# A fourth PSUM bank in the rotations of the Q/K projection and of the attention scores

## The diff under test

The Q and K projections (`proj_group`) and the scores (`emit_scores`) rotate over four PSUM banks, with bank 7 as the fourth, in place of three. In the projection the bank goes by the number of the output chunk `oc` (0 to 7), in Q and in K alike; in the scores it goes by a running count.

```diff
-    pbanks = [BK[0], BK[1], BK[2]]
+    pbanks = [BK[0], BK[1], BK[2], BK[7]]
...
         for oc in range(HC):
-            bank = pbanks[oc % 3]
+            bank = pbanks[oc % 4]
...
-    sc_banks = [BK[0], BK[1], BK[2]]
+    sc_banks = [BK[0], BK[1], BK[2], BK[7]]
...
         for ks in range(ks0, ks1):
-            bank = sc_banks[gsub[0] % 3]
+            bank = sc_banks[gsub[0] % 4]
             gsub[0] += 1
```

## The computation

```python
def attn(x, W_qkv, W_out):                       # 4 sequences of 4096 tokens, H = 1024
    y = jnp.einsum('bsh,oh->bso', x, W_qkv).reshape(*x.shape, 3)
    q, k, v = (y[..., 0], y[..., 1], y[..., 2])
    scores = jnp.einsum('bqh,bkh->bqk', q, k) * scale
    ctx = jnp.einsum('bqk,bkh->bqh', softmax(scores), v)
    return jnp.einsum('bsh,oh->bso', ctx, W_out)

def ffn(x, router_w, w1, b1, w2, b2):            # F = 4096
    probs = softmax(x @ router_w)                # 8 experts, top 2, renormalised
    out = gelu(x @ w1 + b1) @ w2 + b2
    return out * sum(combine)

x = x + layernorm(attn(layernorm(x), W_qkv, W_out))
x = x + layernorm(ffn(layernorm(x), router_w, w1, b1, w2, b2))
```

## Baseline

| what | value |
|---|---|
| time, median of 3 runs | 1801.01 us (1797.0 to 1806.89) |
| profiled execution, its time | 1806.89 us |
| profiled execution, span of the slowest core (core 1) | 1805.3 us |
| TensorE busy (PE) | 1450.5 us, 80% of the span |
| VectorE busy (DVE) | 487.0 us, 27% |
| ScalarE busy (ACT) | 612.5 us, 34% |
| share of PE in the chain that ended last | 71% |
| mean granted TensorE clock, core 1 | 0.902 |

### Profiler output for the unedited kernel

The page is one execution under the profiler, slowest core; times in us unless marked ns, Lnnn a source line. Parts: engine busy times, 40 slices in busy tenths (PEclk is TensorE's granted clock), DMA queues, the critical chain, the costliest instruction groups (busy, mean ns, idle before and its releaser), DMA issues.

```text
span 1805.3 us, 19511 instructions; the slowest of 8 cores (1786.5 to 1805.3 us)
## 1 busy us (share of the span) xinstructions
PE 1450.5 (80%) x6816; PEld 650.9 (36%) x6816; DVE 487.0 (27%) x1006; ACT 612.5 (34%) x1261; POOL 170.8 (9%) x149
## 2 busy tenths in 40 slices
PE   0478787877788888888888888864898898798896
PEld 0233333333333333444433334422343343343342
DVE  0232332344243333333333333322201201201100
ACT  0532023331032333333333333344354354354334
POOL 1000000000000000000000000211013013012003
PEclk9998899998898888888888888886898899998898
DMA  9322012110130111011111011969603003002002
GB/s 138 62 34 47 24 24 47 24 24 1 22 66 7 30 30 30 30 30 30 30 30 30 30 30 30 121 124 169 99 24 94 0 24 93 1 24 71 1 1 82
DMA packets 51616, 81.54 MB, mean 45 GB/s; under 512 B 19648, under 2 KB 27840, under 8 KB 51520
## 3 DMA queue, kind: packets, MB, share of 16 engines
q0 software_dynamic: 27280, 50.35, 16.4%
q1 hardware_dynamic: 24240, 29.94, 5.3%
HBM read 97.08 MB, written 20.97 MB: 65 GB/s over the span
## 4 chain that ended last, share of the span: by engine, by line
PE 71%; DVE 10%; issue 7%; DMA 5%; ACT 4%; POOL 1%; DVEq 0%; ACTq 0%; POOLq 0%; SPq 0%
PE pAll L185 36%; PE pAll L160 32%; PE pAll L216 3%; DMA xgb<-xo 2%; DMA qs<-qstage 2%; DVE ptb L771 2%; DVE vt L511 2%; DVE xfg L454 2%; DVE m L698 1%; ACT diagb L751 1%; DVE qstage L482 1%; DMA x2lt<-x2s 1%; ACT pbuf L709 1%; POOL eot L1218 1%; PE pAll L1082 1%
## 5 line engine op out<-in xcount | busy, mean ns | idle before, releaser
L160 PE MATMUL pAll<-kf,qtile 128*128 128x512 bf16 x1024 | 253.9, 406 | 15.7 <-ACT pbuf L709 7.3
L160 PE MATMUL pAll<-x2f,w1b 128*128 128x512 bf16 x1024 | 241.1, 400 | 25.7 <-ACT h1g L1183 20.6
L185 PE MATMUL pAll<-vt,ptb 128*128 128x512 bf16 x1024 | 226.5, 382 | 0.9 <-DVE ptb L771 0.9
L185 PE MATMUL pAll<-w2b,h1g 128*128 128x512 bf16 x1024 | 221.7, 379 | 4.1 <-ACT h1g L1183 4.1
L698 DVE TENSOR_REDUCE m<-pAll 128x1 f32<-128x512 f32 x128 | 88.5, 691 | 328.5 <-PE pAll L160 326.5
L709 ACT ACTIVATE pbuf<-pAll,nb 128x512 bf16<-128x512 f32 x128 | 87.4, 683 | 243.0 <-DVE nb L703 243.0
L160 PEld LDWEIGHTS pAll<-x2f,w1b 128*128 128x128 bf16 x1024 | 103.7, 102 | 160.6 <-issue 52.9
L160 PEld LDWEIGHTS pAll<-kf,qtile 128*128 128x128 bf16 x1024 | 104.8, 104 | 154.2 <-issue 53.9
L185 PEld LDWEIGHTS pAll<-vt,ptb 128*128 128x128 bf16 x1024 | 100.7, 98 | 124.0 <-issue 5.1
L185 PEld LDWEIGHTS pAll<-w2b,h1g 128*128 128x128 bf16 x1024 | 99.9, 98 | 125.9 <-issue 6.0
L185 PE MATMUL pAll<-wvb,xfg 128*128 128x512 bf16 x512 | 115.7, 379 | 35.4 <-DVE vt L511 35.4
(11 more groups left out here) (110 smaller groups left out, 1146.3 us busy)
## 6 DMA issues: line engine op xcount, KB each, us to landing
xrt<-xo POOLq DMA_DIRECT2D x16, 512.0 KB, 5.5
x2s<-x2t SPq DMA_DIRECT2D x16, 512.0 KB, 3.2
w1b<-w POOLq DMA_DIRECT2D x8, 1024.0 KB, 31.1
w2b<-w POOLq DMA_DIRECT2D x4, 2048.0 KB, 43.6
x2rt<-x2s SPq DMA_DIRECT2D x16, 512.0 KB, 4.1
y<-yt SPq DMA_DIRECT2D x16, 512.0 KB, 2.9
xgb<-xo POOLq DMA_DIRECT2D x16, 256.0 KB, 8.1
qs<-qstage POOLq DMA_DIRECT2D x16, 256.0 KB, 3.4
```

The costliest lines, as they stand in the source:

```text
L160: return e.matmul(o(), l(), r(), start=st, stop=sp)
L185: return e.matmul(o(), l(), r(), start=st, stop=sp)
```

## Measured

New time over old: 0.9852, so faster.

| | before | after |
|---|---|---|
| time, median | 1800.66 us (12 runs) | 1772.8 us (11 runs) |
| ratio, 95% interval | | 0.9852 (0.983 to 0.9873) |
| profiled execution, its time | 1806.89 us | 1770.96 us |
| stage A, mean of 8 cores | 414.9 us | 395.5 us |
| stage B, mean of 8 cores | 719.1 us | 711.0 us |

What follows compares the result with a forecast made beforehand. TensorE was taken to set the pace where the change acts, waiting for banks to be read. Gains of 13.8 + 7.3 + 2 = 23 us on its path gave 1801 to 1778 us; predicted 1779 us, range 1766 to 1792.

Steps and rivals of the forecast that it cites:

- K groups that run ahead in the Q phases: Q/K projection: two K groups run before the seventh Q chunk's eviction, 3.4 us in each of four phases, 13.8 us.
- waits of the attention scores: Attention scores: the fourth group of a tile no longer waits 0.53 us for the exponentials; 14 waits go, 7.3 us.
- waits of the K groups: K projection: evictions held up by the layer-norm statistics cost 2.8 us of waits, of which 2 us were counted as gain.
- the full-level 0.215 us: K projection: time per matmul used to value the two groups run ahead, 2 x 8 x 0.215 = 3.4 us a phase.
- I count all: Transposes behind the scores: their 2.48 us wait for VectorE moves up too, so the full 7.3 us counts.
- The rival: Whole kernel: denser TensorE granted less clock, 0.902 to 0.887, costs 24 us and leaves 1801 us; same 0.11, slower 0.02.

## Looking back

### Why the prediction was right

The forecast was 1779 us (range 1766 to 1792) as a sum of three terms: 13.8 us for K groups that run ahead in the Q phases, 7.3 us for waits of the attention scores, 2 us for waits of the K groups. The measured 1772.8 us lies in it, 27.9 us below before. The direction and the main mechanism were right; one term left out a part, one came out near its size by luck, and one did not exist. That the sum of 23 us is as near to 27.9 as it is owes something to errors that cancel.

**Main cause: the K projection starts behind an earlier eviction.** The prediction said that with four banks K's first group takes a bank that is evicted one pair earlier, so two K groups run ahead of the wait that the store of Q's staging buffer sets. The trace shows just that: the waits for these evictions fell from 18.6 to 5.3 us (means of the cores), 13.3 us against the 13.8 us forecast, and stage A (norm, transposes and the Q, K and V projections) shrank from 414.9 to 395.5 us. Two kernels show that the order decides whether a bank helps: with four banks, but K's first group put on the bank of the seventh Q chunk, Q ran without a wait and stage A still took 411 to 418 us; with the old three banks, but K's first group put on a bank that is evicted a pair earlier, it shrank by 11 to 13 us, as one K group ran ahead in place of two. The rest needs the added bank too. Part of the 19.4 us is the state of the stores in the one profiled execution before: two of its cores, whose Q stores landed late, took 421.9 us, and the other six a mean of 412.6 us, which leaves 17 us of gain by these six.

**Mis-sized in the same term: the clock.** The prediction valued the K matmuls at the full-level 0.215 us and left the clock alone in its sum. Each of the first four token groups has a K phase, 64 matmuls behind its Q projection. Behind a wait of 2.3 to 3.4 us the four K phases of the profiled core had been granted 0.83 to 0.90 and were busy for 64.9 us; in the changed kernel three of the four ran at 1.00 and one at 0.91, and they were busy for 58.3 us. The means of the eight cores are 62.0 and 57.0 us: 5.0 us, which with the 13.3 us of waits makes 18.3 of the 19.4 us by which stage A shrank. With four banks and K on the late bank, behind a wait of 4.2 us, 64 K matmuls took 15.7 us; with four banks and K on the early one they were busy for 14.1 us. That the wait brings the lower clock is what these kernels suggest, not a fixed rule: before the change, 5 of 32 K phases ran at 1.00 behind waits of 2.5 to 4.0 us.

**Near in size by luck, wrong in mechanism: the scores.** The prediction counted all 14 waits for the exponentials, 7.3 us, because the transposes behind them would move up too. The waits did go, the transposes did move up, and stage B shrank by 8.1 us. But an attention tile (128 queries, from its output projection to the next) settles at 44.37 us in both kernels: the scores and transposes became 0.89 us shorter, and the next two score groups 0.88 us longer. In both kernels a stretch of 6.83 us at the half level (1.2 GHz) begins around the transposes, counted from the start of the tile's output projection after 17.16 us before and after 18.04 us now; so it lies more on these score groups (mean granted clock 0.62, before 0.74) and less on the transposes, which wait for VectorE anyway (0.81, before 0.69). Why it begins 0.88 us later in the tile stays open. Ten steady tiles together gained 0.2 us. The step that failed is "I count all": the time came from the first four tiles (4.2 us), the last tile and the output projection behind it (2.5 us) and the start of the stage (1.2 us, within the spread of the cores). A kernel with the fourth bank in the scores alone shows the same steady tile, so it does not come from stage A. Why the first tiles gain and the later ones settle at the old length was not tried. By the means of the eight cores the first three periods took 41.19, 43.12 and 43.95 us, where before they took 43.21, 44.45 and 44.68 us. The short ones are those at a higher clock, and some cores had short ones before too. Core 6 of the changed kernel (start:end, length, busy time and instructions of PE, PEld, DVE, ACT and POOL, granted clock, DMA share, GB/s), which took 41.54, 43.20 and 44.71 us for the same three before:

```profile
520.67:562.70 42.03, 37.20 (x181) 17.36 (x186) 14.06 (x32) 10.58 (x27) 0.00 (x0) 0.92 0.00 1
562.70:603.99 41.29, 35.35 (x181) 17.01 (x185) 15.41 (x33) 14.76 (x38) 2.92 (x2) 0.96 0.11 32
603.99:646.80 42.81, 37.10 (x180) 17.39 (x185) 15.40 (x33) 14.76 (x38) 2.90 (x2) 0.92 0.11 32
```

The Trainium skill's page "TensorE: Matmul & The Clock Gate", section "A second HAM failure mode: psum-queue depth-cycling", tells of a matmul kernel that rotates through PSUM banks, idles briefly between its groups and so swings between the two clock levels, at a cost in throughput. The trace agrees with the swing (0.62 to 1.00 within one tile) and adds that a bank more did not stop it here, where another wait of the tile, 2.48 us for VectorE, remained.

**A term that did not exist.** 2 us were counted for K groups said to be held up by layer-norm statistics. Those waits are 2.8 us before and after. They stand ahead of K's first group in three groups that have no Q phase, and the timeline of the kernel before shows what they are:

```profile
326.35 0.69 DVE L454 CAST xfg<-pAll 128x512 bf16<-128x512 f32 x1 [0.24 <-PE pAll L216]
326.96 0.16 DVE L400 TENSOR_SCALAR m<-sm 128x4 f32<-128x4 f32 x1
...
327.19 3.15 PE L160 MATMUL pAll<-xfg,wkb 128*128 128x512 bf16 x7 [0.94 <-DVE m L400]
```

By the kernel's code K waits for its last transposed input (`xfg`, done at 327.04) and not for the statistics; the small statistics instruction behind it on VectorE merely ended last before K started at 327.19. A further bank did not change it.

**The rival** was that a denser TensorE is granted less clock and nothing is gained. Over the whole kernel the opposite happened: the granted clock rose by 0.010 on the profiled cores (by 0.0065 in the median of the eight) and TensorE was busy for 14.5 us less. Within the steady attention tile nothing was gained, as the rival says, but not by less clock: its mean granted clock is 0.88 in both kernels, and its half-level time only falls on more work.

### What to carry to other kernels

Where one buffer rotation serves two loops, look up which eviction the second loop's first group must wait for: starting it on a bank read early was worth 11 to 13 us here without an added bank, and an added bank started in the wrong place gave nothing. A wait ahead of TensorE costs its own length and, where the clock falls behind it, the slower matmuls too (here 5.0 us beside 13.3 us of waits); but taking a small wait out of a periodic loop that has a longer one left can give nothing, so compare the period of the loop before and after, not the sum of the waits.

### What the runs showed that was not expected

The attention tiles settled at the same length, 44.36 to 44.38 us in the last five full periods of every core, in the kernel before and in the changed one, while its waits and the places of its clock changes differed. The 256 KB store of the Q staging buffer took 2.6 to 3.9 us to land, its median differing from core to core (2.6 to 3.4 us before), and with three banks the length of stage A went with it: 412 to 413 us on the six cores with 2.6 to 2.9 us, 421.9 us on the two with 3.3 to 3.4 us. That held with K on the early bank as well (398 to 400 against 410 to 412 us), where Q itself still waited, 4 to 5 us in the four phases of the first cores and 12 to 13 us of the others. With four banks and K on the early bank less of it was left: 392 to 399 us in all, with medians of 2.6 to 3.4 us.
